# Gates of the first chunk made on chip for all sixteen experts, instead of for five

### What is the reference?

```python
x = x + tanh(g_xattn) * attention(layernorm(x), ctx, ctx, mask)   # 16 heads of 8, 64 x 64 per batch
h = layernorm(x)
logits = h @ gate_w.T                                             # tokens x 16
_, sel = top_k(logits + expert_bias, 4)
g = zeros(T, 16).at[rows, sel].add(softmax(take_along_axis(logits, sel)))
routed = sum(g[:, e:e + 1] * swiglu(h, w1[e], w2[e], w3[e]) for e in range(16))
x = x + tanh(g_ffn) * (swiglu(h, sw1, sw2, sw3) + routed)
# swiglu(x, wg, wd, wu) = silu(x @ wg.T) * (x @ wu.T) @ wd.T, all 128 wide
```

### What does the change do?

The number of experts whose gates are spread on chip in the first chunk, EARLY, goes from 5 to 16. In the first chunk nothing is written to the scratch and nothing is read from it; both serve the second chunk alone. The selecting matrices are no longer stored: the matmul reads one column of `pick`, repeated 128 times by its access pattern, and the step `rows` that built them is gone. A spread whose destination holds staged weights waits until all of them are split. The ring of `gated_hid` has 6 buffers in place of 5. ORDER is new throughout: eleven more `spread` steps lie between `up1` 5 and `up1` 15, and the steps of the attention and the weight splits stand in other places (`w_rest` 2 and 3 are earlier, `ln1_stats` 1 too).

```diff
-GATED = 5
+GATED = 6
-EARLY = 5
+EARLY = 16
...
-        pick, rows_of = sb("pick", [128, EXPERTS]), sb("rows_of", [128, EARLY, 128], F32R)
+        pick = sb("pick", [128, EXPERTS], F32R)
...
-                if step == "gateT":
+                if step == "gateT" and n > 0:
 
                     at = cols(CHUNKS[n])
-                    sp.wait_ge(g_c, n + 1)
+                    sp.wait_ge(g_c, 1)
                     sp.dma_start(gate_scr[:, at], gateTr[:, at]).then_inc(d_scr, 16)
-                    sp.wait_ge(d_scr, 16 * (n + 1))
+                    sp.wait_ge(d_scr, 16)
                     for experts, landed in zip(GATE_GROUPS, d_gate):
                         group = slice(*experts)
-                        if n == 0 and group.stop <= EARLY:
-                            continue
-                        if n == 0 and group.stop * CH > EXPERTS * CH - STAGED:
-
-                            sp.wait_ge(w_lo, 2 * len(PIECES))
-                        if n > 0:
-
-                            sp.wait_ge(f_gated, EXPERTS * (n - 1) + group.stop)
+
+                        sp.wait_ge(f_gated, EXPERTS * (n - 1) + group.stop)
                         sp.dma_start(gate_b[:, group, :], gate_scr[group, at].partition_broadcast(128)).then_inc(landed, 16)
...
                 if step == "spread":
                     pe.wait_ge(g_s, 1)
-                    pe.wait_ge(c_rows, 1)
-                    pe.matmul(take(SPREAD_BANKS[n % 2], g_b, n + 1)[:, :], rows_of[:, n, :], gate2T[:, :],
+                    pe.wait_ge(c_pick, 1)
+                    pe.matmul(take(SPREAD_BANKS[n % 2], g_b, n + 1)[:, :], pick[:, n:n + 1].to_broadcast([128, 128]),
+                              gate2T[:, :],
                               start=True, stop=True).then_inc(g_mm, 1)
...
-                if step == "rows":
-                    act.wait_ge(c_pick, 1)
-                    act.activation(rows_of[:, :, :], pick[:, 0:EARLY].unsqueeze(2).to_broadcast([128, EARLY, 128]),
-                                   ACT.Copy).then_inc(c_rows, 1)
...
                 if step == "spread":
                     act.wait_ge(g_mm, n + 1)
+                    if (n + 1) * CH > EXPERTS * CH - STAGED:
+
+                        act.wait_ge(w_lo, 2 * len(PIECES))
                     act.activation(gate_b[:, n, :], bank[SPREAD_BANKS[n % 2]][:, 0:CH], ACT.Copy).then_inc(g_b, 1)
...
-                    if n < STEPS and e < EARLY:
+                    if n < STEPS:
                         pool.wait_ge(g_b, e + 1)
                     for i, (first, _) in enumerate(GATE_GROUPS):
-                        if e == first and (n >= STEPS or e >= EARLY):
-                            pool.wait_ge(d_gate[i], 16 if i < early else 16 * (n // STEPS + 1))
+                        if e == first and n >= STEPS:
+                            pool.wait_ge(d_gate[i], 16)
```

More of the change, by code:

```diff
@@ L63 @@
 ORDER = [
[L64 to L72, removed]
[3 rows of a table removed]
-    ("logits", 0), ("diag", 2), ("diag", 3), ("up1", 0), ("router", 0, 0), ("router", 0, 1), ("router", 0, 2),
@@ L77 @@
[L77 to L81, removed]
[7 rows of a table removed]
@@ L89 @@
-    ("router", 1, 3), ("router", 1, 4), ("router", 1, 5), ("up3", 9), ("up3", 10), ("logits", 1), ("up1", 10),
-    ("down", 6), ("down", 7), ("down", 8), ("gexp", 1), ("router", 1, 6), ("router", 1, 7), ("up3", 11),
[8 rows of a table removed]
-    ("down", 27), ("down", 28), ("down", 29), ("up3", 33), ("down", 30), ("down", 31), ("down", 32),
-    ("down", 33), ("out", 0), ("y", 1), ("out", 1),
+    ("ln1_stats", 0), ("ln1_scale", 0), ("xT", 0), ("ln1_stats", 1), ("k_fast", 0), ("w_high", 0),
+    ("q_fast", 0), ("w_rest", 0), ("q_slow", 1), ("diag", 0), ("w_high", 1), ("scores", 0), ("ln1_scale", 1),
@@ new lines @@
+    ("scores", 1), ("v", 0), ("q_rest", 1), ("w_rest", 1), ("k_slow", 1), ("scores", 2), ("k_rest", 1),
+    ("max", 0), ("w_high", 2), ("max", 1), ("scores", 3), ("w_rest", 2), ("max", 2), ("max", 3), ("small", 0),
+    ("v_sum", 0), ("neg", 0), ("maxT", 0), ("v", 1), ("v_sum", 1), ("v_split", 0), ("q_stack", 1), ("xT", 1),
+    ("diag", 1), ("k_stack", 1), ("st", 0), ("st", 1), ("st", 2), ("scores", 4), ("scores", 5), ("max", 4),
+    ("q_slow", 2), ("max", 5), ("scores", 6), ("scores", 7), ("max", 6), ("st", 3), ("max", 7), ("pv", 0),
@@ new lines @@
+    ("pv", 1), ("neg", 1), ("pv", 2), ("maxT", 1), ("v_split", 1), ("norm", 0), ("k_slow", 2), ("pv", 3),
[4 rows of a table added]
+    ("logits", 0), ("diag", 2), ("up1", 0), ("router", 0, 0), ("router", 0, 1), ("router", 0, 2),
+    ("router", 0, 3), ("router", 0, 4), ("router", 0, 5), ("gexp", 0), ("router", 0, 6), ("max", 8),
+    ("router", 0, 7), ("up3", 0), ("scores", 8), ("up1", 1), ("scores", 9), ("scores", 10), ("v_split", 2),
+    ("max", 9), ("max", 10), ("max", 11), ("up3", 1), ("gateT", 0), ("up1", 2), ("scores", 11), ("neg", 2),
@@ new lines @@
+    ("diag", 3), ("up3", 2), ("spread", 0), ("spread", 1), ("max", 12), ("up3", 3), ("spread", 2),
+    ("spread", 3), ("up1", 3), ("scores", 12), ("spread", 4), ("maxT", 2), ("up1", 4), ("scores", 13),
+    ("scores", 14), ("max", 13), ("up1", 5), ("max", 14), ("scores", 15), ("spread", 5), ("max", 15),
[5 rows of a table added]
+    ("up3", 8), ("spread", 10), ("spread", 11), ("down", 4), ("up1", 8), ("x2T", 2), ("down", 5),
+    ("ln2_scale", 3), ("down", 6), ("x2T", 3), ("up1", 9), ("x2_rest", 3), ("up1", 10), ("logits", 1),
@@ L101 @@
+    ("router", 1, 0), ("router", 1, 1), ("router", 1, 2), ("router", 1, 3), ("router", 1, 4), ("router", 1, 5),
+    ("up3", 9), ("up3", 10), ("gexp", 1), ("spread", 12), ("spread", 13), ("down", 7), ("down", 8),
+    ("up1", 11), ("router", 1, 6), ("up1", 12), ("spread", 14), ("spread", 15), ("down", 9), ("router", 1, 7),
[8 rows of a table added]
+    ("down", 28), ("down", 29), ("down", 30), ("down", 31), ("out", 0), ("down", 32), ("down", 33), ("y", 1),
+    ("out", 1),
 ]
@@ L236, in build @@
         d_gate = sems("d_gate", len(GATE_GROUPS))
-        c_tanh, c_mask, c_id16, c_pick, c_rows, c_gate, c_bv = (
-            sem(f"c_{n}") for n in ("tanh", "mask", "id16", "pick", "rows", "gate", "bv"))
+        c_tanh, c_mask, c_id16, c_pick, c_gate, c_bv = (
+            sem(f"c_{n}") for n in ("tanh", "mask", "id16", "pick", "gate", "bv"))
         z_rows, g_s, g_mm, g_b = sem("z_rows"), sem("r_g_s"), sem("r_g_mm"), sem("r_g_b")
@@ L563, in _ @@
                     pe.wait_ge(g_done, n + 1)
-                    dst = take(M, g_c, n + 1)
+                    dst = take(M, *((g_s, 1) if n == 0 else (g_c, 1)))
                     for i, t in enumerate(tiles(CHUNKS[n])):
@@ L674, in _ @@
                         act.activation(gate2T[0:2 * EXPERTS, :], bank[M][0:2 * EXPERTS, 0:CH], ACT.Copy).then_inc(g_s, 1)
-                    act.activation(gateTr[:, cols(CHUNKS[n])], bank[M][2 * EXPERTS:3 * EXPERTS, 0:CH],
-                                   ACT.Copy).then_inc(g_c, 1)
+                    else:
+                        act.activation(gateTr[:, cols(CHUNKS[n])], bank[M][2 * EXPERTS:3 * EXPERTS, 0:CH],
+                                       ACT.Copy).then_inc(g_c, 1)
                 if step == "spread":
                     act.wait_ge(g_mm, n + 1)
+                    if (n + 1) * CH > EXPERTS * CH - STAGED:
+                        act.wait_ge(w_lo, 2 * len(PIECES))
                     act.activation(gate_b[:, n, :], bank[SPREAD_BANKS[n % 2]][:, 0:CH], ACT.Copy).then_inc(g_b, 1)
@@ L793, in _ @@
                     dve.wait_ge(d_pack_a, 16)
-                    dve.tensor_reduce(pick[:, :], ident[:, 0:2 * EXPERTS].rearrange("k (r e) -> k e r", e=EXPERTS),
-                                      AX_X, ALU.add).then_inc(c_pick, 1)
+                    dve.tensor_tensor(pick[:, :], ident[:, 0:EXPERTS], ident[:, EXPERTS:2 * EXPERTS], ALU.add).then_inc(c_pick, 1)
                     for g in range(GROUPS):
@@ L974, in _ @@
                     e = expert(n)
-                    early = sum(b <= EARLY for _, b in GATE_GROUPS)
-                    if n < STEPS and e < EARLY:
+                    if n < STEPS:
                         pool.wait_ge(g_b, e + 1)
                     for i, (first, _) in enumerate(GATE_GROUPS):
-                        if e == first and (n >= STEPS or e >= EARLY):
-                            pool.wait_ge(d_gate[i], 16 if i < early else 16 * (n // STEPS + 1))
+                        if e == first and n >= STEPS:
+                            pool.wait_ge(d_gate[i], 16)
                     pool.wait_ge(f_hid, n + 1)
```

### What does the profiler show before the change?

The page is one execution under the profiler, slowest core; times in us unless marked ns, Lnnn a source line. Parts: engine busy times, 40 slices in busy tenths (PEclk is TensorE's granted clock), DMA queues, the critical chain, the costliest instruction groups (busy, mean ns, idle before and its releaser), DMA issues.

```text
span 176.2 us, 2436 instructions; the slowest of 8 cores (170.7 to 176.2 us)
## 1 busy us (share of the span) xinstructions
PE 132.3 (75%) x760; PEld 85.1 (48%) x760; DVE 82.9 (47%) x260; ACT 71.5 (41%) x133; POOL 89.9 (51%) x91
## 2 busy tenths in 40 slices
PE   5179068677714989990005999999999999999992
PEld 2066055254503855630002576756866675865551
DVE  0537899465563987730000267498433140423313
ACT  3057602746908477870003755412523141421401
POOL 8812602537968045993000768525945275627800
PEclk9957956785555589999555569999999999999999
DMA  5956315100683000189996000000058646950004
GB/s 147 270 173 183 150 42 107 63 4 9 170 208 113 0 0 11 36 73 126 155 163 113 4 0 0 0 4 0 7 110 126 138 139 144 154 148 0 0 0 119
DMA packets 11005, 15.01 MB, mean 85 GB/s; under 512 B 1098, under 2 KB 6218, under 8 KB 10866
## 3 DMA queue, kind: packets, MB, share of 16 engines
q1 hardware_dynamic: 10442, 14.05, 37.4%
q10 hardware_dynamic: 552, 0.82, 1.7%
HBM read 13.42 MB, written 1.38 MB: 84 GB/s over the span
## 4 chain that ended last, share of the span: by engine, by line
PE 58%; DVE 13%; DMA 12%; POOL 7%; ACT 4%; issue 4%; POOLq 0%; DVEq 0%; ACTq 0%
PE bank L431 16%; DMA q_diag<-maxT_s 12%; PE bank L445 9%; PE bank L447 8%; PE bank L446 8%; DVE row_max L862 3%; DVE q_diag L841 3%; POOL probs_l L967 3%; PE bank L522 2%; PE bank L490 2%; PE bank L461 2%; PE bank L505 2%; PE bank L478 1%; PE bank L483 1%; POOL q_stack L922 1%
## 5 line engine op out<-in xcount | busy, mean ns | idle before, releaser
L984 POOL TENSOR_TENSOR gated_hid<-hid,gate_b 128x512 f32<-128x512 f32 x32 | 40.6, 1284 | 28.0 <-DVE hid L906 10.9
L684 ACT ACTIVATE silu<-bank 128x512 f32<-128x512 f32 x34 | 20.3, 598 | 42.5 <-PE bank L447 21.9
L906 DVE TENSOR_TENSOR hid<-silu,bank 128x512 f32<-128x512 f32 x32 | 21.7, 686 | 30.6 <-PE bank L447 17.9
L445 PE MATMUL bank<-x_h,w_h 128*128 128x512 f32 x68 | 33.4, 490 | 0.3 <-ACT silu L684 0.2
L431 PE MATMUL bank<-gated_hid,w_s 128*128 128x512 f32 x68 | 33.0, 611 | 0.0
L967 POOL TENSOR_TENSOR probs_l<-probs,probs_h 128x512 f16<-128x512 f32 x16 | 18.1, 1154 | 20.2 <-ACT probs_h L651 20.2
L447 PE MATMUL bank<-x_l,w_h 128*128 128x512 f32 x68 | 28.0, 412 | 0.0
L446 PE MATMUL bank<-x_h,w_l 128*128 128x512 f32 x68 | 28.0, 411 | 0.0
L522 PE MATMUL bank<-q_diag,k_stack 100*64 100x256 f16 x64 | 8.2, 375 | 18.5 <-DMA q_diag<-maxT_s 17.4
L649 ACT ACTIVATE probs<-bank 128x512 f32<-128x512 f32 x16 | 9.7, 605 | 21.7 <-PE bank L522 21.7
L431 PEld LDWEIGHTS bank<-gated_hid,w_s 128*128 128x128 f32 x68 | 12.8, 193 | 10.3 <-issue 8.8
(11 more groups left out here) (120 smaller groups left out, 194.8 us busy)
## 6 DMA issues: line engine op xcount, KB each, us to landing
gate_b<-gate_scr SPq DMA_DIRECT2D x4, 1024.0 KB, 23.3
gate_b<-gate_scr SPq DMA_DIRECT2D x3, 768.0 KB, 12.8
w_s<-in_w2T SPq DMA_DIRECT2D x1, 1088.0 KB, 8.1
gate_b<-in_w1T SPq DMA_DIRECT2D x2, 320.0 KB, 5.9
gate_b<-in_w3T SPq DMA_DIRECT2D x2, 320.0 KB, 6.2
x_s<-in_x SPq DMA_DIRECT2D x2, 256.0 KB, 5.0
gate_b<-gate_scr SPq DMA_DIRECT2D x1, 512.0 KB, 6.0
out_dram<-x_s SPq DMA_DIRECT2D x4, 128.0 KB, 1.9
```

What stands on the lines that cost most here:

```text
L445: pe.matmul(dst[:, :], hi[:, w, :], x2_h[:, at], start=True, stop=False)
L684: act.activation(silu[n % 2][:, :], bank[h_bank(n, 0)][:, :], ACT.Silu).then_inc(f_silu, 1)
L906: dve.tensor_tensor(dst[:, :], silu[n % 2][:, :], bank[h_bank(n, 1)][:, :], ALU.mult).then_inc(f_hid, 1)
L984: pool.tensor_tensor(gated_hid[n % GATED][:, :], hid[n % 2][:, :], gate_b[:, e, :], ALU.mult).then_inc(f_gated, 1)
```

### What were the times without the change?

| | before |
|---|---|
| time, median of 2 runs | 179.92 us |
| the profiled execution: its own time, its span | 178.01 us, 176.2 us (slowest core; cores 170.7 to 176.2) |
| TensorE busy | 132.3 us, 75% |
| VectorE, ScalarE, GpSimd busy | 82.9, 71.5, 89.9 us |
| chain that ended last, by engine | PE 58%, DVE 13%, DMA 12%, POOL 7%, ACT 4%, issue 4% |
| largest of its lines that are not matmuls | DMA q_diag<-maxT_s, 12% |
| gate_b<-gate_scr, 4 experts a transfer | 1024 KB, 23.3 us from issue to landing |
| DMA traffic | 15.01 MB, 85 GB/s on average |

### What did the forecast say?

The prediction took the kernel to be bound around the change by a transfer, not an engine. Its terms, -15.8 - 3.5 + 2.5 + 1.5 = -15.3 us, took 179.9 to 164.6 us, range 161 to 169.

### What happened to the run time?

The edit saved 6.4% of the run time.

The changed kernel takes 167.92 us (median of 12 runs) where the kernel before takes 178.65 us (median of 10). The ratio is 0.936, 95% interval 0.931 to 0.941: faster by 6.4%, or by that ratio 11.5 us of the 179.92 us that the forecast started from (10.7 us between the two medians). The forecast was 164.6 us with a range of 161 to 169. In some executions the cores of one die get a lower clock and the time is longer; the medians here are over all executions of a kernel and the ratios over the undisturbed ones alone, so a ratio is not exactly the quotient of its two medians. The profiled execution took 167.67 us, with a span of 165.7 us on the slowest core (cores 162.8 to 165.7).

A forecast was written before the change was run, and what follows sets the result against it.

The forecast's parts named there:

- The stall: Fourth quarter's maxima transfer to q_diag: landing again in about 2.6 us instead of 18.4 takes 15.8 us off the chain.
- The clock: After the stall, some 9.8 us of work ran at half speed; clock staying up saves at most 4.9 us, counted 3.5.
- Eleven spreads: Added first-chunk spreads: 2.5 us of TensorE passes, plus 1.5 us of new gaps where expert work shares banks with them.
- The second chunk's broadcasts: Gate broadcasts that stay for the second chunk, behind TensorE busy throughout; no cost entered in the sum.
- The way to the maxima: Reordered opening, weight splits on GpSimd ahead of the first softmax: may shift the time 2 us either way, not summed.
- The feared way to the other side: Copies and earlier splits delay the softmax, equally long waits, clock falls, near 181 us; chances 0.03 within 2%, 0.01 slower.

### Why the forecast held, and why it was 3 us too low

The main cause of the gain is that a 16 KB transfer on the critical path is no longer issued behind 2.8 MB of gate broadcasts. Before, the fourth quarter's maxima were issued at 76.18 us, and the chain's step to their landing took 18.43 us. TensorE stood idle for 15.6 of them (waits from 76 to 100 us: in total, times, longest):

```profile
PE bank L522 <- DMA q_diag<-maxT_s: 15.6, 1, 15.6
```

With the broadcasts in the same kernel merely held until the maxima had landed, same bytes, same order, no spread, the time fell to a ratio of 0.939 of the kernel before (0.924 to 0.954); the whole change reaches 0.936 (0.931 to 0.941). It is the order of issue that counts, and making the gates on TensorE was one way to clear it.

Step by step:

- **The stall, 15.8 us forecast: right.** In the kernel before without its broadcasts, the stretch from the maxima to the last matmul that needs them (`st`) fell from 22.2 to 5.9 us, 16.3 us; in the changed kernel, whose order differs, by 15.5 us.
- **The clock, 3.5 us forecast: too large.** The forecast took the half-speed stretch up to 104.3 us from one core, the slowest, where the clock came back last. On the others it was back between 96.0 and 103.3 us, on five of eight by 99.6, while work had resumed at about 94. With the broadcasts left out, the stretch from the last `st` to the end of the last `down` (the last expert product) took 71.8 to 72.1 us on the four cores without a pause, against 71.6 to 73.1 us before. The kernel with one broadcast ahead of the maxima and two behind gives the price core by core: over the same stretch five cores whose clock was back by the last `st`, or within 0.4 us, take 71.5 us, and three with 2.2, 4.5 and 5.3 us more at half speed take 72.2, 72.6 and 72.7. So 5 us at half speed cost about 1 us there, not 2.5. Another 0.5 us may lie in the 16.3 us above (16.3 - 15.8).
- **Eleven spreads, 2.5 us of passes and 1.5 us of new gaps: too large.** A spread does start a pass of 0.23 us, but with eleven of them left out the last `down` ended only 0.7 us earlier, and the times could not be told apart. On the slowest cores TensorE then had 2.9 us of gaps from 80 to 120 us, against 1.6 with them: they fill gaps. Passes and gaps together cost some 0.7 us, not 4.0.
- **The second chunk's broadcasts, no cost forecast: right.** In the changed kernel no pause of TensorE over 0.5 us lies between 84 us and the last `down`. It is no matter of course: in the kernel before without its first broadcasts four cores paused 1.7 to 2.5 us for them.
- **The way to the maxima, "2 us either way" and nothing in the sum: this is the step that made the time too low.** The changed kernel reaches the fourth quarter's maxima at 79.2 us where the kernel before was there at 75.6, 3.6 us later. Some 2.2 us of it lie in the opening, ahead of the first expert. There the first sum of v has moved ahead of the first quarter's maxima, and the small constants from an earlier place to right before them. The first maxima leave 2.0 us later; with both steps moved behind them they left 1.5 us earlier, of which 0.2 to 0.8 us reached the end. The other 1.3 us lie between the first expert and the maxima. VectorE's copies into q_diag for the fourth quarter, which the kernel before has ahead of the first expert, now lie there on the chain, with 2.70 us on the slowest core. TensorE also does some expert work earlier (the sixth expert step's products and two more spreads stand ahead, one `down` and one `st` behind). Neither was tried alone. With the old order up to the first expert, but these copies left where the new order has them, 2.8 us were won at the first expert and 1.3 us at the end.

Luck brought the number close, in two places. First, the clock and the spreads were both too large, with opposite signs (3.5 us won, 4.0 lost), and nearly cancel: from the maxima on the forecast was -15.3 us and the traces show -14.5 (94.5 to 80.0). The measured sizes do not add up to that: 16.3 us for the stall, about 1 for the clock and 0.7 back for the spreads would be some 16.6. The kernel before without its broadcasts needs 77.7 to 78.0 us from the maxima to the last `down` on its cores without a pause, the changed kernel 80.0. So some 1.5 us are lost behind the maxima that the spreads do not explain; they go with the new order there, and no run takes them apart. With the 3.6 us on the way to the maxima the traces give -10.9 in all. Second, the forecast started from 179.92 us, where the median of ten executions is 178.65: the gain between the medians is 10.7 us, 4.6 less than the 15.3 forecast, though the time came out only 3.3 us higher.

What the removed bytes are worth, beyond being issued ahead of the maxima: without any broadcast in the first chunk the old order reaches 0.918 (0.906 to 0.931), with them moved behind 0.939. The intervals overlap, but the traces say the same: with them moved behind, TensorE stood idle for 2.2 to 3.9 us at 92 to 97 us on every core, and without them it did not. The changed kernel does without those bytes too, and its ratio of 0.936 shows that little of this is left in it: its later maxima and its order behind them take it up.

The feared way to the other side, a softmax so slowed by the copies that it waits as long, did not come: ScalarE is busy 17.2 of the 20 us from 80 to 100 us, and TensorE still 19.0.

### What carries over to other kernels?

When a small transfer on the chain takes many times what its like took earlier, look at what was issued shortly before it, by any engine, and try holding the large ones back by one wait before rewriting how their data is made: that one wait brought 0.939 here. Read what the clock costs from all cores, not from the slowest, where it comes back last. When a change brings a new order of everything, put a number on the way to the stage in question as well, by the steps that each in-order engine has ahead of the results the chain needs: here a group of copies that moved across the first expert was as large as the forecast's smaller terms.

### What did the runs show of the hardware?

**A small transfer waits before its first packet.** In the trace of the kernel before (core 4), the 16 KB issued at 76.18 us have their first packet at 87.49 us, 11.3 us later, and their last at 94.31, between packets of the broadcasts. With one broadcast ahead the first packet comes 6.0 us after the issue (76.26 to 82.22) and all are through 0.5 us later; with the broadcasts held behind, 1.2 us after the issue (core 7, 76.05 to 77.25), again within 0.5 us. The wait follows the packets ahead, not a fixed time. The broadcasts consist of packets of 2 KB: with one ahead (384 packets) the first of the maxima's starts once 335 to 380 of them have started, over the eight cores; with three ahead (1,408) once 705 to 948 have. The transfers are issued by two engines, SyncE and ScalarE, and that did not keep them apart. The Trainium skill, "DMA: Bandwidth & Descriptors", section "Queues, rings and completion order", says that each DMA engine takes turns between the queues it has work for, a packet at a time. The last 6.8 us, with packets of both queues mixed, fit this. The 11.3 us before the first packet are more than turns by the packet would cost if the DMA engines had the maxima's work from the issue on; whether they had it, no run shows. What holds the first packet was not tried.

**TensorE pauses behind bulk transfers, and no wait explains it.** With the broadcasts held behind the maxima, TensorE stands idle on all eight cores for 2.2 to 3.9 us at 92 to 97 us, where the DMA engines are fully busy (a share of 1.02 from 90 to 100 us on core 7). It waits for no semaphore that the profile shows, and GpSimd waits for no gate there. On each core a 16 KB packet of the instruction queue (q8) starts between 0.1 us before and 1.3 us after the pause begins. With no broadcast in flight that packet comes some 12 us earlier (81.2 to 84.5 us, against 91.8 to 94.5), and there is no pause. That the instructions came late is a reading of these times; whose instructions the packet holds no trace shows.

**VectorE is stretched beside GpSimd.** The four copies into q_diag take 1.66 us when GpSimd is idle, and much longer when its weight split runs. The timeline of core 4 of the changed kernel:

```profile
17.38 4.30 DVE L837 TENSOR_SCALAR q_diag<-q_stack,pack_b_s 98x1024 f16<-98x1024 f16 x4
17.79 3.20 POOL L957 TENSOR_TENSOR w_l<-gate_b,w_h 128x640 fp32r<-128x640 f32 x2 [0.99 <-ACT w_h L624]
...
55.39 2.49 POOL L957 TENSOR_TENSOR w_l<-gate_b,w_h 128x512 fp32r<-128x512 f32 x2
57.95 1.66 DVE L837 TENSOR_SCALAR q_diag<-q_stack,pack_b_s 98x1024 f16<-98x1024 f16 x4
```

The first four lose 2.64 us beside a split of 3.20 us; the second four start as the split ends and lose nothing. The Trainium skill, "SBUF — State Buffer", section "SBUF: two separate sides", says that VectorE in some modes and GpSimd share one pair of ports under an exclusive lock, held for a whole instruction, so that the later one waits. The trace agrees: most of the split's time is lost, not a share of it. In the kernel before, the same split held up a cast and a subtraction of the small constants instead, which take 0.17 us each in the changed kernel (timeline of core 4):

```profile
18.39 3.03 POOL L961 TENSOR_TENSOR w_l<-gate_b,w_h 128x640 fp32r<-128x640 f32 x2 [3.88 <-ACT w_h L631]
18.60 1.37 DVE L854 CAST gate_hl<-pack_b_s 128x16 fp32r<-128x16 f32 x1
20.00 1.46 DVE L856 TENSOR_TENSOR gate_hl<-pack_b_s,gate_hl 128x16 fp32r<-128x16 f32 x1
```

Neither order was spared; the cost moved.
